# Turning the differences by transposing DMAs in place of TensorE, and moving the weight loads to ScalarE's queue

## What was changed

The differences are turned by two transposing DMAs a step, one for each pair of heads, from SyncE's queue straight into `dt`; TensorE's eight transposes a step and ScalarE's move are gone. GpSimd, before it writes a slot of `d` again, and TensorE, before it weighs, wait for those DMAs, which count on one semaphore for even steps and one for odd. The loads of the query, key, value and output weights are issued by ScalarE, ahead of the steps of the second layer. TensorE does the first half of the convolution, and the matmuls on constant data, between the two halves of the scores.

```diff
+                for t in range(ALL_STEPS):
+                    done = ALL_STEPS * L + t
+                    sp.wait_ge(differences_ready, done + 1)
+                    if t == 0:
+                        sp.wait_ge(first_points_ready, j + 1)
+                    if done >= 3:
+                        sp.wait_ge(weighed, done - 2)
+                    for q in range(PAIRS):
+                        sp.dma_start_transpose(G["dt"][:, t % 3, :, P * q:P * (q + 1)],
+                                               G["d"][:, t % 2, q, :]).then_inc(differences_turned[t % 2], 16)
...
+        def turned_count(done):
+            return 16 * PAIRS * (done // 2 + 1)
...
                         pool.wait_ge(scores_ready, base + t - 1)
+                        pool.wait_ge(differences_turned[t % 2], turned_count(base + t - 2))
...
-                def turned_out(t):
-                    act.wait_ge(differences_turned, base + t + 1)
-                    if base + t >= 3:
-                        act.wait_ge(weighed, base + t - 2)
-                    n = PAIRS * P * tiles(t)
-                    act.activation(G["dt"][:, t % 3].rearrange("p a c -> p (a c)")[:, 0:n], turned_ps[:, 0, :].bitcast(F16)[:, 0:n],
-                                   ACT.Copy).then_inc(turned_moved, 1)
...
                 sorted_out(L, 0)
+
+                if L:
+                    act.wait_ge(method_permuted, METHODS * len(LB))
+                    for n, part in enumerate(QKV_ORDER):
+                        raw = w_qkv[:, KC * n + 1:KC * (n + 1) + 1, :]
+                        if part < 2:
+                            act.dma_start(raw, w_q[:, CHUNK * part:CHUNK * (part + 1)]
+                                          .rearrange("(k p) n -> p k n", p=P)).then_inc(qkv_weights_loaded[n], 16)
+                        else:
...
+                    for half in range(2):
+                        first = (KC + 1) * half + 1
+                        act.dma_start(marks_area[:, first:first + KC, :],
+                                      w_o[:, CHUNK * half:CHUNK * (half + 1)].rearrange("(k p) n -> p k n", p=P)).then_inc(out_weights_loaded, 16)
...
                     head_scores(0).then_inc(first_heads_scored, 1)
-                    if base + t >= 1:
-                        pe.wait_ge(turned_moved, base + t)
-                    for tile in range(TILES):
-                        for q in range(PAIRS):
-                            o0 = PAIRS * P * tile + P * q
-                            ins = pe.transpose(turned_ps[:, 0, :].bitcast(F16)[:, o0:o0 + P],
-                                               G["d"][:, par, q, P * tile:P * (tile + 1)], ident16[:])
-                    ins.then_inc(differences_turned, 1)
+                    conv_first()
...
                     pe.wait_ge(weights_high, base + t + 1)
-                    if t == ALL_STEPS - 1:
-                        pe.wait_ge(turned_moved, base + t + 1)
+                    pe.wait_ge(differences_turned[t % 2], turned_count(base + t))
```

More of the change, by code:

```diff
@@ L310, in program @@
         borders_set = sem("borders_set")
-        differences_ready, scores_ready, differences_turned, turned_moved = (sem(n) for n in ("differences_ready", "scores_ready", "differences_turned", "turned_moved"))
+        differences_ready, scores_ready = (sem(n) for n in ("differences_ready", "scores_ready"))
+        differences_turned = [sem(f"differences_turned_{par}") for par in range(2)]
         maxima_ready, maxima_taken_off, exponentials_ready = (sem(n) for n in ("maxima_ready", "maxima_taken_off", "exponentials_ready"))
@@ L757, in _ @@
                 sorted_out(L, 0)
+                if L:
[6 more added lines that the diff above has]
+                        else:
+                            act.dma_start(raw[:, :, 0:KV], w_k.rearrange("(k p) n -> p k n", p=P)).then_inc(qkv_weights_loaded[n], 16)
+                            act.dma_start(raw[:, :, KV:2 * KV], w_v.rearrange("(k p) n -> p k n", p=P)).then_inc(qkv_weights_loaded[n], 16)
+                    for half in range(2):
+                        first = (KC + 1) * half + 1
+                        act.dma_start(marks_area[:, first:first + KC, :],
+                                      w_o[:, CHUNK * half:CHUNK * (half + 1)].rearrange("(k p) n -> p k n", p=P)).then_inc(out_weights_loaded, 16)
                 act.activation(small[:, 14:15], eps[:], ACT.Exp)
@@ L792, in step @@
                 def step(t, par, b):
-                    if t < ALL_STEPS:
-                        turned_out(t)
                     for c in pool_chunks(L, t):
@@ L1000, in _, with gram @@
                 base = ALL_STEPS * L
-                def gram(t, par):
+                def gram(t, par, conv_first):
                     pe.wait_ge(differences_ready, base + t + 1)
@@ L1093, in step, with conv_first @@
                 def step(t, par, b):
+                    def conv_first():
+                        if t + 1 < len(WARM_UP_LAYER[L]):
+                            dense(conv_ps[:, 0, :], WARM_UP_LAYER[L][t + 1])
+                        if 3 <= t <= ALL_STEPS + 2:
+                            conv(t - 3, (t - 3) % 2, b, 0)
                     if t < ALL_STEPS:
-                        gram(t, par)
+                        gram(t, par, conv_first)
                     else:
-                        if t == ALL_STEPS:
-                            pe.wait_ge(turned_moved, base + ALL_STEPS)
                         if t == ALL_STEPS + 3 and L:
@@ L1704, in _ @@
                     dve.wait_ge(scores_ready, base - 1)
+                    dve.wait_ge(differences_turned[0], turned_count(base - 2))
                 first_points(dve, 0).then_inc(first_points_ready, 1)
```

## The computation

```python
x16 = x.astype(jnp.float16).astype(jnp.float32)        # neighbours minus centre
qh = x16.reshape(B * N, k, nheads, headdim)            # k = 10, headdim = 64
scores = jnp.einsum('bihd,bjhd->bhij', qh, qh) / np.float32(np.sqrt(headdim))
attn = jax.nn.softmax(scores, axis=-1)
out = jnp.einsum('bhij,bjhd->bihd', attn, qh).reshape(B * N, k, total)
fused = out @ W_lin.T + b_lin
...
h1 = jnp.einsum('oc,bnkc->bonk', W_conv1, g1)
feats1 = _lrelu(_instance_norm(h1, (2, 3))).max(axis=-1)
...
x = x + _L0_attn_ref(_layernorm(x), Wq, Wk, Wv, Wo)
x = x + _L0_ffn_ref(_layernorm(x), A, B, Wr)
```

## Baseline

| | |
|---|---|
| time, median of 3 runs | 457.57 us |
| the profiled execution's own time | 458.43 us |
| span in the profile, slowest of 8 cores | 456.6 us |
| busy: TensorE, its weight loads, VectorE, ScalarE, GpSimd | 75%, 44%, 74%, 66%, 47% |
| chain that ended last: ScalarE, TensorE, VectorE, issue | 28%, 26%, 23%, 17% |
| steps of the first layer, first and last move of transposed differences in the second | about 88 to 205 us; 242.3 and 369.0 us |
| mean DMA rate over the span | 51 GB/s |

### Profiler output for the unedited kernel

One profiled execution on the slowest core, in us unless ns is written; L12 is line 12 of the kernel. 1 busy time (PEld: TensorE's weight loads), 2 busy tenths in 40 slices (PEclk: granted clock), 3 DMA queues, 4 the chain that ended last, 5 costly groups with the idle time before them and its releaser, 6 DMA issues.

```text
span 456.6 us, 18291 instructions; the slowest of 8 cores (449.8 to 456.6 us)
## 1 busy us (share of the span) xinstructions
PE 342.6 (75%) x8067; PEld 200.3 (44%) x8067; DVE 337.1 (74%) x851; ACT 300.7 (66%) x556; POOL 215.6 (47%) x201
## 2 busy tenths in 40 slices
PE   0320389698877888879979758787878788978986
PEld 0220359444444444534954324443434433344554
DVE  5999995678999899887045538887787864847675
ACT  2146171359999999993233659999999996024641
POOL 2074130437888666530022647888888863101410
PEclk9999989999999999999997879988989898999989
DMA  6200304710000000001439950000000000005030
GB/s 120 94 1 2 97 1 68 191 48 4 4 4 5 3 4 4 4 4 17 79 87 321 329 191 4 4 4 1 4 4 3 4 26 2 0 1 181 4 93 6
DMA packets 15439, 23.13 MB, mean 51 GB/s; under 512 B 4128, under 2 KB 7680, under 8 KB 15360
## 3 DMA queue, kind: packets, MB, share of 16 engines
q1 hardware_dynamic: 13552, 20.60, 15.9%
q10 hardware_dynamic: 1808, 1.36, 1.5%
HBM read 19.78 MB, written 0.08 MB: 43 GB/s over the span
## 4 chain that ended last, share of the span: by engine, by line
ACT 28%; PE 26%; DVE 23%; issue 17%; SPq 3%; POOL 2%; DMA 1%; ACTq 0%; DVEq 0%; POOLq 0%
ACT work L776 9%; ACT work L726 5%; PE weighed_ps L983 3%; PE conv_ps L972 3%; SPq L452 3%; ACT scores_ps L733 3%; ACT work L788 3%; PE conv_ps L1080 2%; PE conv_ps L1073 2%; DVE w_qkv L1418 2%; PE scores_ps L1020 2%; ACT w_qkv L704 2%; DVE w_qkv L1416 2%; ACT work L740 2%; PE turned_ps L1032 2%
## 5 line engine op out<-in xcount | busy, mean ns | idle before, releaser
L540 POOL TENSOR_TENSOR work<-work 128x480 f16<-128x480 f32 (+1 forms) x88 | 88.1, 1023 | 61.2 <-DVE work L1557 33.9
L776 ACT ACTIVATE work<-weighed_ps 64x480 f32<-64x480 f32 (+1 forms) x176 | 97.3, 553 | 6.8 <-PE weighed_ps L1057 5.7
L556 POOL TENSOR_TENSOR work<-work 128x512 f16<-128x512 f32 (+1 forms) x44 | 50.5, 1148 | 67.8 <-ACT work L740 67.8
L1073 PE MATMUL conv_ps<-work,w_nb 128*128 128x480 f32 (+1 forms) x88 | 48.1, 630 | 33.5 <-ACT work L788 33.5
L726 ACT ACTIVATE work<-turned_ps 128x1024 f16<-128x1024 f16 (+1 forms) x44 | 44.2, 1004 | 19.5 <-PE turned_ps L1032 18.6
L1618 DVE TENSOR_REDUCE mx<-scores_ps 128x16 f32<-128x480 f32 (+1 forms) x44 | 28.2, 640 | 37.8 <-PE scores_ps L1020 37.6
L1080 PE MATMUL conv_ps<-work,w_nb 128*128 128x480 f32 (+1 forms) x88 | 49.8, 650 | 0.0
L518 POOL TENSOR_TENSOR w_qkv<-w_qkv 128x512 bf16<-128x512 f32 x28 | 33.6, 1204 | 21.1 <-ACT w_qkv L704 19.9
L1020 PE MATMUL scores_ps<-work 64*32 64x30 f16 x2816 | 35.0, 175 | 7.6 <-issue 7.5
L1057 PEld LDWEIGHTS weighed_ps<-work 30*128 30x128 f16 x2752 | 26.6, 96 | 29.9 <-issue 29.7
L1020 PEld LDWEIGHTS scores_ps<-work 64*32 64x32 f16 x2816 | 24.6, 91 | 33.1 <-issue 28.7
(11 more groups left out here) (279 smaller groups left out, 683.4 us busy)
## 6 DMA issues: line engine op xcount, KB each, us to landing
w_qkv<-w_q SPq DMA_DIRECT2D x2, 2048.0 KB, 20.2
marks_area<-w_o SPq DMA_DIRECT2D x2, 2048.0 KB, 23.8
work<-key_scratch SPq DMA_DIRECT2D x4, 512.0 KB, 4.5
work<-feats SPq DMA_DIRECT2D x32, 64.0 KB, 2.5
w_up_area<-w_a SPq DMA_DIRECT2D x1, 2048.0 KB, 12.1
w_qkv<-w_a SPq DMA_DIRECT2D x1, 2048.0 KB, 10.6
w_qkv<-w_k SPq DMA_DIRECT2D x1, 1024.0 KB, 9.0
w_qkv<-w_v SPq DMA_DIRECT2D x1, 1024.0 KB, 11.8
```

Of the source, the lines that this page charges most:

```text
L540: ins = pool.tensor_tensor(over(G["d"][:, slot, g, 32 * first:], [[32, n // GROUP], [K, GROUP], [1, K]]), over(G["sorted_t"][:, b, g, cols ...
L556: pool.tensor_tensor(G["a_lo"][:, 1 - par, blocks], G["et"][:, 1 - par, blocks], G["a_hi"][:, 1 - par, blocks], ALU.subtract).then_inc(wei ...
L776: ins = act.activation(over(G["u"][rows, par, q, :], [[ROWS, STRIPS], [ROWS * STRIPS, tiles(t)], [1, ROWS]]), over(weighed_ps[rows, 0, c0: ...
L1073: pe.matmul(to, w_nb[:, L, 0, :], G["u"][:, par, 0, 0:n * K], start=True, stop=False)
```

## Timing with the edit

The kernel now needs 14.3% more time.

The changed kernel takes 523.52 us (median of 4 runs, 522.62 to 524.08) against 458.13 us before in the same runs: a ratio of 1.143, 95% interval 1.141 to 1.146. It is slower by 65 us, above the range of 436 to 490 us.

A forecast was written before the change was run, and what follows sets the result against it. The prediction took VectorE to bound the first layer's steps and GpSimd the second's once ScalarE was relieved. It summed 457.6 - 15 (steps) + 6 (held ScalarE queue) + 2 (shared DMA engines) to about 450 us, range 436 to 490 us.

The forecast's parts named there:

- VectorE bounds the first layer at 4.73 to 5.37 us: First-layer steps: with ScalarE down to some 3.9 us, VectorE's busy time sets the step, gaining about 3 us over 22 steps.
- The gain it counted, 15 us off less 2 us for shared DMA engines: Both layers' steps: about 3 us off the first, 12 off the second; 2 us back for transposes sharing DMA engines.
- The stretch of 5.00 us: First layer, kernel before: a step taken as about 5.0 us, with ScalarE busy for 4.90 and VectorE for 4.73 us.
- the step of 5.37 us with VectorE busy throughout: First layer, kernel before: another step, whose 5.37 us was taken as the upper end of VectorE's bound.
- 22 us of issuing, of which 6 us would show: ScalarE's queue before the second layer's steps: issuing weight loads holds it from about 233 to near 255 us, costing 6 us.
- 11 us of delay: Second layer's start: ScalarE's first exponentials, at 244.09 us before, come 11 us late, half of it hidden under crawling steps.
- The rival that was named: Both layers: a transposing DMA pair takes 6 us and sets 44 steps, losing about 25 us, about 490 us; slower overall 0.42.

## Afterwards

### Why the prediction was wrong

**The main cause, which the prediction left out: the order on TensorE.** The diff also moved the first half of the convolution in front of the second half of the scores. TensorE takes its work in program order, and the convolution of step t-3 has to wait until ScalarE has moved the convolution of step t-4 out of its bank. ScalarE makes that move after the exponentials of step t-1, and those need the scores of step t-1. With the convolution in front, the scores of step t hang on the scores of step t-1 through a ring of convolution, scores, maximum, subtraction, exponentials, two moves, a rounding and a move: 6.18 us in the changed kernel's trace at a granted clock of 0.96, with VectorE and ScalarE busy for under 4.6 us each. Behind both halves of the scores, the same wait holds only the scores of the step after, so such a chain covers two steps; that is read from the program, and the times bear it out. Moving only the convolution, in the kernel before, cost 38 us (496.93 against 459.0 us). Putting only the convolution back, in the changed kernel, took away 69 us (454.5 against 523.52 us). The mean step of the first layer's 22 steps (from exponentials to exponentials) and the granted clock from 112 to 205 us, each on the slowest core:

| kernel | time, us | mean step, us | clock |
|---|---|---|---|
| before | 459.0 | 5.00 | 1.00 |
| changed | 523.52 | 6.59 | 0.71 |
| changed, the convolution put back | 454.5 | 4.83 | 0.93 |
| before, only the convolution moved | 496.93 | 6.29 | 0.91 |
| before, only the weight loads moved to ScalarE | 468.49 | 4.98 | 1.00 |
| changed, TensorE's transposes kept as filler | 512.31 | 6.22 | 0.90 |

**The step that failed: "VectorE bounds the first layer at 4.73 to 5.37 us".** The prediction took the busy time of the fullest engine that remains as the length of a step. That holds only while the order of the work lets engines run ahead, and the moved convolution took that away: no engine was busy for more than 4.6 us of a step of 6.18 us. The prediction put the new order at nothing and gave no reason. With the order undone its count held closely: a step of 4.71 us has ScalarE busy for 3.93 us (said: 3.9) and VectorE for 4.57 us (said: 4.73). The gain it counted, 15 us off less 2 us for shared DMA engines, measured 14.0 us between two kernels that differ by the transposes alone. In their slowest cores 3.1 us of it lie in the first layer's steps (said: 3) and 11 us in the second's (said: 12, less the 2). So the size was right, for a kernel that was not the one changed.

Two of its readings were loose, and cost it little. The stretch of 5.00 us that it took for a step of the first layer is not one: steps there took 4.85 us. And the step of 5.37 us with VectorE busy throughout was no floor: one comparison on VectorE (128x1024 elements) took 1.34 us in it and 0.46 us in a step at 183 us. With the convolution put back, in the same part of the layer, it took 0.49 us in a step of 4.5 us. No run shows what stretched it.

**The clock was not in the sum.** In the middle of the first layer's steps the granted clock was 1.00 before and 0.71 after the change, a mixture of its two levels, 1.2 and 2.4 GHz. The cause is missing work of TensorE in steps that are now longer, and it takes both. With longer steps alone (only the convolution moved, in the kernel before) the clock was 0.91 there, and with the transposes gone alone (the convolution put back, in the changed kernel) 0.93. With eight transposes a step kept as filler in the changed kernel, it was 0.90 there and the time 11 us lower (512.31 us). The lower level lengthens the matmuls of the ring itself: the first pair of the convolution took 1.94 us in place of 1.04 when the granted clock of the step was 0.55, and that step took 7.14 us in place of 6.18. The Trainium skill, "TensorE: Matmul & The Clock Gate", What's actually happening, says that a throttled clock is the array's default and activity releases it; the trace agrees, since more work raised the granted clock from 0.71 to 0.90.

**The held queue of ScalarE was foreseen, but sized too small.** The prediction said 22 us of issuing, of which 6 us would show. ScalarE was held for 21.9 to 22.9 us, and with the loads alone moved to its queue the kernel before took 468.49 us, 9.5 us more. What it had too small is the delay and not the share that is hidden. It counted 11 us of delay and hid half, 5 us. On the slowest cores the time from the last exponentials of the first layer to the first of the second grew by 14.9 us (48.0 to 62.9), and the second layer's steps won back 5.6 us (126.4 to 120.8). The issuing began 2.4 us later on ScalarE than on SyncE (235.99 against 233.58 us), and a table load of 1.28 us came behind it before the exponentials could start. The Trainium skill, "DMA: Bandwidth & Descriptors", Issuing engines are not separate DMA queues, calls the time to initiate a DMA "usually small relative to the DMA itself"; here the two output loads held their issuer for 14.11 us against a median of 26.0 us to landing, and the measurement decides.

**The rival that was named did not come about.** The prediction feared that a pair of transposing DMAs takes 6 us and sets the step, for a time of 490 us. One took about 1.3 us to issue and 2.6 us to land, and with the DMAs in place and only the convolution put back the kernel took 454.5 us. So the kernel is slower, but not for the reason that the prediction named. Only while the 8 MB of weights came in did the DMAs take 10.8 us to land (last section).

**What is left.** The 65 us are about 38 us of order, 9.5 us of the held queue and 11 us of clock, which leaves about 7 us. The terms come from different kernels and need not add up. The 14 us that the transposes bring do not show, because ScalarE's 1.02 us move was in no part of the ring. The rest lies in the second layer's steps. From their first exponentials to their last they took 125.3 us before, 131.6 us with only the convolution moved, 120.2 us with only the loads moved, and 131.9 us in the changed kernel with the filler (medians of the eight cores). The first three would give 126.5 us for the fourth, 5.4 us less than it took. One candidate is that steps held by the ring can't win back the late start, as they did with only the loads moved. Another is the transposing DMAs that landed late beside the weights: in the changed kernel GpSimd stood 14.4 us waiting for one between 277 and 315 us. But the changed kernel with the convolution put back has such late landings too (12.3 us, median), and its second layer's steps took only 109.7 us. No run took the two apart.

### What to carry to other kernels

When a change moves a piece of work within an in-order queue, follow what that piece waits for, all the way round to itself, and count how many steps of the loop the ring covers; a step is at least the longer of the fullest engine's busy time and of ring length divided by steps covered. Here that is 6.18 us over one step in the changed kernel, against 4.57 us of VectorE. Work taken off a full engine brings nothing if another ring becomes longer than that. Put large loads on the queue of an engine that has nothing to do while it issues them, not on the one that the next stage waits for: here that cost 9.5 us.

### What the runs showed of the hardware that was not expected

A transposing DMA of 128x512 elements of 2 bytes, from one place of the core's own memory to another, landed in 2.6 us when little else was moving, but in 10.8 us (median; 3.4 to 13.8) while the weights came in on the other queue. The DMA issues of the changed kernel between 277 and 315 us:

```profile
q10 hardware_dynamic: 5734, 9.97, 84.7%
q1 hardware_dynamic: 4352, 1.05, 20.4%
...
marks_area<-w_o ACTq DMA_DIRECT2D x2, 2048.0 KB, 26.0
w_qkv<-w_q ACTq DMA_DIRECT2D x1, 2048.0 KB, 23.2
work<-work SPq DMA_TRANSPOSE x9, 10.8
```

Here a queue of its own did not shield a small DMA from large ones. The Trainium skill, "DMA: Bandwidth & Descriptors", Rules for kernel authors, says that DMAs of all issuing engines run on the same 16 DMA engines and interleave, and the trace agrees with these 10.8 us.

Eight transposes a step whose result nobody reads made the changed kernel 11 us faster (512.31 against 523.52 us), as they raised the granted clock over the first layer's steps from 0.71 to 0.90.
